# New order of all engines in a gated attention and expert block, with the setup put where its results are used

## The diff under test

Four things. (1) The order of every engine is new, with other banks for TensorE's steps; the steps and how many rounds a group needs for them (the numbers behind +) stay nearly as they were, and the rounds are cut at another place. (2) The input rows of the first group are loaded ahead of the weights. (3) Ahead of the rounds GpSimd fills `half` and the value buffer of X, and VectorE the two stack buffers of X; GpSimd fills those of S in the first group's X.lo.q step. (4) The setup results are computed in steps of the first group: `b2g` in X.ln, `b1e` between X.at and X.w1, `qkw` in S.ln, each with a semaphore of its own.

```diff
@@ -71,29 +71,29 @@
 
 ORDER = {
     "PE": """
-        X.s1.3.1+2@2 S.s2.0.0+4@4 M.e1.w2+5@0 S.s2.0.1+4@2 S.s2.1.0+4@6 X.xk+1@5 X.nmT+2@4 X.xnT+1@2 S.s2.1.1+4@0
-        S.s2.2.0+4@4 S.pv.0+4@3 S.v+3@7 S.s2.2.1+4@0 S.pv.1+4@6 S.s2.3.0+4@4 S.s2.3.1+4@0 S.pv.2+4@2 S.tk+3@5
-        X.s2.0.0+2@3 S.pv.3+4@1 S.tq+3@0 X.s2.0.1+2@5 M.e2.l3+5@3 X.xq+1@2 X.s2.1.0+2@6 S.wo+4@1 M.e3.out+5@5
-        M.e0.out+5@0 X.s2.1.1+2@3 X.pv.0+2@1 X.s2.2.0+2@6 M.e2.out+5@3 X.s2.2.1+2@4 X.pv.1+2@2 X.s2.3.0+2@6
-        X.s2.3.1+2@0 M.e1.out+5@4 X.pv.2+2@3 X.pv.3+2@7 S.xfT+4@5 S.s1.0.0+3@0 S.s1.0.1+3@6 M.e3.down+4@2 X.w1.0+2@5
-        S.s1.1.0+3@0 X.w1.1+2@3 S.s1.1.1+3@4 S.s1.2.0+3@6 X.w2+2@1 X.xv+1@0 X.s1.0.0+1@4 M.e3.up+4@2 X.s1.0.1+1@6
-        M.e0.up+4@4 X.s1.1.0+1@2 S.s1.2.1+3@0 S.s1.3.0+3@6 X.s1.1.1+1@4 M.e2.l1+4@2 S.s1.3.1+3@0 M.e1.w1+4@6 S.nmT+3@0
-        S.hT+2@3 M.e2.l2+4@0 X.s1.2.0+1@6 X.s1.2.1+1@4 S.qk.0+2@2 S.qk.1+2@3 X.s1.3.0+1@0 S.gate+4@7""",
+        S.pv.2+4@3 M.e3.out+5@2 X.s2.1.0+2@5 X.s2.1.1+2@3 S.pv.3+4@1 X.pv.0+2@0 X.s2.2.0+2@5 X.s2.2.1+2@3 X.pv.1+2@7
+        X.s2.3.0+2@0 M.e0.up+5@5 X.pv.2+2@4 X.s2.3.1+2@0 X.xnT+1@7 S.wo+4@3 X.pv.3+2@4 X.xq+1@2 M.e2.l3+5@0
+        S.s1.0.0+3@5 S.s1.0.1+3@3 M.e0.out+5@7 M.e2.out+5@6 M.e1.out+5@2 X.w1.0+2@0 S.s1.1.0+3@6 X.w1.1+2@5
+        S.s1.1.1+3@3 S.s1.2.0+3@1 S.xfT+4@0 X.w2+2@5 M.e2.l1+4@6 X.xv+1@1 S.s1.2.1+3@2 X.s1.0.0+1@6 M.e1.w1+4@4
+        S.s1.3.0+3@6 S.s1.3.1+3@1 M.e3.down+4@0 S.gate+4@7 X.s1.0.1+1@4 S.v+3@1 X.s1.1.0+1@6 S.hT+2@0 S.nmT+3@3
+        X.s1.1.1+1@1 X.s1.2.0+1@6 X.s1.2.1+1@4 S.qk.0+2@0 S.qk.1+2@2 X.s1.3.0+1@0 X.s1.3.1+1@3 M.e2.l2+4@6 X.nmT+1@4
+        M.e3.up+4@1 M.e1.w2+4@4 S.s2.0.0+3@6 S.s2.0.1+3@0 S.s2.1.0+3@2 X.xk@6 S.s2.1.1+3@4 S.pv.0+3@7 S.s2.2.0+3@0
+        S.s2.2.1+3@2 S.pv.1+3@5 S.s2.3.0+3@0 X.s2.0.0+1@2 S.tk+2@4 S.tq+2@7 X.s2.0.1+1@0 S.s2.3.1+3@5""",
     "ACT": """
-        M.e1.w1+4 M.e2.l2+4 S.qk.0+2 S.qk.1+2 S.sq+2 S.s2.0.0+3 S.s2.0.1+3 X.hi.k X.nmT+1 S.s2.1.0+3 S.s2.1.1+3
-        S.s2.2.0+3 X.xnT S.s2.2.1+3 S.s2.3.0+3 S.s2.3.1+3 S.hi.k+2 X.s2.0.0+1 S.hi.q+2 S.v+2 X.s2.0.1+1 S.ge+4
-        M.e2.l3+4 X.hi.q X.s2.1.0+1 X.s2.1.1+1 S.ss+3 X.s2.2.0+1 X.s2.2.1+1 X.s2.3.0+1 X.s2.3.1+1 S.xfT+3 M.e3.down+3
-        X.w1.0+1 X.w1.1+1 M.e3.up+3 X.xv M.e0.up+3 M.e2.l1+3 S.nmT+2 S.hT+1""",
+        S.qk.1+2 S.sq+2 M.e2.l2+4 X.nmT+1 M.e3.up+4 S.ge+4 S.s2.0.0+3 S.s2.0.1+3 S.s2.1.0+3 X.hi.k S.s2.1.1+3
+        S.s2.2.0+3 S.s2.2.1+3 S.s2.3.0+3 X.s2.0.0+1 S.hi.k+2 X.s2.0.1+1 S.s2.3.1+3 S.hi.q+2 X.s2.1.0+1 X.s2.1.1+1
+        X.s2.2.0+1 X.s2.2.1+1 X.s2.3.0+1 X.s2.3.1+1 X.xnT M.e0.up+4 S.ss+3 X.hi.q M.e2.l3+4 X.w1.0+1 X.w1.1+1 S.xfT+3
+        M.e2.l1+3 X.xv M.e1.w1+3 M.e3.down+3 S.v+2 S.hT+1 S.nmT+2 S.qk.0+1""",
     "DVE": """
-        M.e0.out+5 X.pv.0+2 M.e2.out+5 X.pv.1+2 M.e1.out+5 X.pv.2+2 X.pv.3+2 X.at+2 S.s1.0.0+3 S.s1.0.1+3 S.s1.1.0+3
-        S.s1.1.1+3 S.s1.2.0+3 S.fin+4 X.w2+2 X.s1.0.0+1 S.ln+2 X.s1.0.1+1 X.s1.1.0+1 S.s1.2.1+3 S.s1.3.0+3 S.s1.3.1+3
-        S.nm+3 X.s1.1.1+1 X.ln X.s1.2.0+1 X.s1.2.1+1 X.s1.3.0+1 S.gate+4 X.s1.3.1+1 X.nm+1 S.g1+4 M.e1.w2+4 X.r.k
-        S.qkn+2 S.pv.0+3 S.pv.1+3 S.r.k+2 S.pv.2+3 S.pv.3+3 S.at+3 S.r.q+2 S.g2+4 X.r.q S.wo+3 M.e3.out+4""",
+        X.w2+2 S.ln+2 X.s1.0.0+1 S.s1.2.1+3 S.s1.3.0+3 S.s1.3.1+3 S.gate+4 S.nm+3 X.s1.0.1+1 X.s1.1.0+1 X.s1.1.1+1
+        X.s1.2.0+1 X.s1.2.1+1 S.g1+4 X.s1.3.0+1 X.s1.3.1+1 X.nm+1 S.qkn+2 M.e1.w2+4 X.ln X.r.k S.pv.0+3 S.pv.1+3
+        S.g2+4 S.r.k+2 S.pv.2+3 S.r.q+2 S.pv.3+3 X.pv.0+1 S.at+3 X.pv.1+1 M.e3.out+4 X.pv.2+1 S.wo+3 X.pv.3+1 X.at+1
+        X.r.q S.s1.0.0+2 S.s1.0.1+2 M.e0.out+4 M.e2.out+4 M.e1.out+4 S.s1.1.0+2 S.s1.1.1+2 S.s1.2.0+2 S.fin+3""",
     "POOL": """
-        S.hn+2 X.xn S.lo.k+2 S.lo.q+2 X.lo.k X.lo.q S.xf+3 S.xl+2 X.xb""",
+        S.lo.k+3 S.lo.q+3 X.lo.k+1 S.xf+4 X.lo.q+1 S.xl+3 X.xb+1 S.hn+2 X.xn""",
...
@@ -121,7 +121,7 @@
 
 ORDER, LATE_BY, BANK = read_order()
 LAST = GROUPS + max(LATE_BY.values()) - 1
-CLEARED = 11
+CLEARED = 9
 
 
...
@@ -317,9 +320,6 @@
 
         @block.sync
         def _(sp):
-            sp.dma_start(ew[:], early).then_inc(early_in, 16)
-            sp.dma_start(cw[:], consts).then_inc(consts_in, 16)
-
             def put(stage, o, src, slots):
                 for s in slots:
                     sp.dma_start(stackT[stage, o][s::SLOT_ROWS, :, :], src[:]).then_inc(sems[f"{stage.lower()}_p{o}"], 16)
@@ -332,6 +332,9 @@
                         sp.wait_ge(sems["x_xb"], now.at("x_xb", 1, back=1))
                     sp.dma_start(x_in[:].rearrange("p b d -> p (b d)"),
                                  x[:, now.g * GT:(now.g + 1) * GT]).then_inc(sems["x_load"], 16)
+                    if now.first():
+                        sp.dma_start(ew[:], early).then_inc(early_in, 16)
+                        sp.dma_start(cw[:], consts).then_inc(consts_in, 16)
                     if now.had():
                         sp.wait_ge(made["X", ("xk",)], now.use("X", ("xk",), back=1))
                         sp.wait_ge(made["X", ("xv",)], now.use("X", ("xv",), back=1))
@@ -375,18 +378,17 @@
 
         @block.gpsimd
         def _(pool):
-            n = 0
-            for s in "XS":
-                fills = [(v_nat[s][:], 0.0)]
-                fills += [(stackT[s, "k"][:], 1.0), (stackT[s, "q"][:], 0.0)]
-                fills += [(v_nat[s][:, :, one:one + 1], 1.0) for one in (16, 49)]
+            def fill(n, *fills):
+
                 for to, value in fills:
                     pool.memset(to, value).then_inc(cleared, 1)
                     n += 1
                     pool.wait_ge(cleared, n)
-            pool.memset(half[:], -0.5).then_inc(cleared, 1)
-            pool.wait_ge(cleared, CLEARED)
-            pool.wait_ge(setup, 3)
+
+            def values(s):
+                return [(v_nat[s][:], 0.0)] + [(v_nat[s][:, :, one:one + 1], 1.0) for one in (16, 49)]
+
+            fill(0, (half[:], -0.5), *values("X"))
 
             def emit(now, stage, step):
                 kind, pre = step[0], stage.lower()
@@ -424,6 +428,8 @@
                     pool.wait_ge(sems[f"{pre}_mid"], now.at(f"{pre}_mid", n))
                     pool.tensor_tensor(lo[stage, o][:], left[stage, o][:], mid[stage, o][:], ALU.subtract
                                        ).then_inc(sems[f"{pre}_lo"], 1)
+                    if now.first() and (stage, o) == ("X", "q"):
+                        fill(4, *values("S"), (stackT["S", "k"][:], 1.0), (stackT["S", "q"][:], 0.0))
                 elif (stage, kind) == ("S", "hn"):
                     ch = Chain(sems, "s_hs", now)
                     var = s_mv[:, :, 1]
@@ -487,8 +493,6 @@
         def _(sc):
             sc.wait_ge(early_in, 16)
             sc.activation(tg[:], ew[:, E_AT["gx"][0]:E_AT["gf"][1]], ACT.Tanh).then_inc(gates, 1)
-            sc.wait_ge(late_in, 16)
-            sc.wait_ge(setup, 3)
 
             def v_view(stage):
                 return v_nat[stage][:].rearrange("m r (p c) -> m r p c", p=2)[:, :, :, 0:HD]
...
@@ -557,7 +567,7 @@
                     if now.apart(stage, ("pv", GB - 1)):
                         sc.wait_ge(made[stage, ("pv", GB - 1)], now.use(stage, ("pv", GB - 1), back=1))
                     if now.first():
-                        sc.wait_ge(cleared, CLEARED)
+                        sc.wait_ge(cleared, 4 if stage == "X" else CLEARED)
                     sc.copy(v_view(stage), src[0:n].rearrange("m (r p d) -> m r p d", p=2, d=HD)
                             ).then_inc(taken[stage, step], 1)
                 elif (stage, kind) == ("S", "ss"):
@@ -592,14 +602,8 @@
 
         @block.vector
         def _(dve):
-            dve.wait_ge(early_in, 16)
-            dve.wait_ge(late_in, 16)
-            dve.wait_ge(gates, 1)
-            dve.tensor_scalar(b2g[:], e_("b2"), tg[:, 0:1], None, ALU.mult).then_inc(setup, 1)
-            dve.tensor_tensor(qkw[:], l_("qnw"), l_("knw"), ALU.mult).then_inc(setup, 1)
-            dve.wait_ge(biased, 1)
-            dve.tensor_tensor(b1e[:], psum[:, 0:2], e_("b1"), ALU.add).then_inc(setup, 1)
-            dve.wait_ge(setup, 3)
+            dve.memset(stackT["X", "k"][:], 1.0).then_inc(cleared_x, 1)
+            dve.memset(stackT["X", "q"][:], 0.0).then_inc(cleared_x, 1)
 
             def layer_norm(ch, src, stat, mv):
                 for b in range(GB):
@@ -662,6 +666,10 @@
                     if now.had():
                         dve.wait_ge(sems["x_xs"], now.at("x_xs", 3, back=1))
                     layer_norm(Chain(sems, "x_ln", now), x_in, x_stat, x_mv)
+                    if now.first():
+                        dve.wait_ge(early_in, 16)
+                        dve.wait_ge(gates, 1)
+                        dve.tensor_scalar(b2g[:], e_("b2"), tg[:, 0:1], None, ALU.mult).then_inc(b2_ready, 1)
                 elif kind == "r":
                     o = step[1]
                     n = 1 + (o == "q")
...
@@ -722,6 +732,9 @@
                     dve.transpose(attT[stage][:], att[stage][:]).then_inc(ch.sem, 1)
```

(41 more changed lines are left out.)

## The computation

```python
x = x + tanh(g_xattn[0]) * xattn(layernorm(x), ctx_768, ...)   # stage X: 16 heads of 8 channels
x = x + tanh(g_ffn[0]) * ffn(layernorm(x), ...)                # stages S and M

def xattn(x, y, Wq, bq, Wk, bk, Wv, bv, W1, b1, W2, b2):
    ...
    attn = softmax(einsum('bnhd,bmhd->bhnm', q, k) * scale)
    out = einsum('bhnm,bmhd->bnhd', attn, v).reshape(B, N, IMAGE_DIM)
    return relu(out @ W1 + b1) @ W2 + b2

def ffn(x, ...):
    h = rms(x, n1_w)
    q, k, v = rms(heads(wq), qn_w), rms(heads(wk), kn_w), heads(wv)
    ...                                       # causal softmax attention, wo, residual
    ao = ao.at[:, :, :32].set(0.0)
    x = x + ao
    xf = rms(x, n2_w)
    ...                                       # softmax over 4 experts, the top 2 weighted
    o0 = gelu(xf @ e0_up.T) @ e0_down.T
    o1 = silu(xf @ e1_w1.T) * (xf @ e1_w2.T) @ e1_down.T
    o2 = gelu(gelu(gelu(xf @ e2_l1.T) @ e2_l2.T) @ e2_l3.T) @ e2_l4.T
    o3 = gelu(gelu(xf @ e3_down.T) @ e3_up.T) @ e3_out.T
    moe = wts[:, 0:1] * o0 + ... + wts[:, 3:4] * o3
    return x + moe.reshape(B, T, C).at[:, :, :32].set(0.0)
```

## Baseline

| | before |
|---|---|
| time, median of 3 runs | 1084.66 us (1084.51 to 1085.0) |
| the profiled execution | 1084.94 us, span 1083.0 us |
| TensorE (PE) busy | 1005.0 us (93%) |
| VectorE (DVE) busy | 748.3 us (69%) |
| ScalarE (ACT) busy | 641.7 us (59%) |
| GpSimd (POOL) busy | 341.3 us (32%) |
| mean granted clock of TensorE | 0.965 |
| TensorE in the chain of waits | 87% of the span |

### Profiler output for the unedited kernel

The page is one execution under the profiler, slowest core; times in us unless marked ns, Lnnn a source line. Parts: engine busy times, 40 slices in busy tenths (PEclk is TensorE's granted clock), DMA queues, the critical chain, the costliest instruction groups (busy, mean ns, idle before and its releaser), DMA issues.

```text
span 1083.0 us, 30409 instructions
## 1 busy us (share of the span) xinstructions
PE 1005.0 (93%) x12228; PEld 652.3 (60%) x12228; DVE 748.3 (69%) x1747; ACT 641.7 (59%) x861; POOL 341.3 (32%) x623
## 2 busy tenths in 40 slices
PE   2457789999999999999999999999999999999998
PEld 1245465756667575666757575666757575666565
DVE  1335767877777777877777777877777787775653
ACT  1225185748476675848576574848567574847354
POOL 8224334332323434232323433242233423131100
PEclk9567699999999999999999999999999999999999
DMA  3222231221204031221204022220303122201000
GB/s 113 62 62 67 59 90 35 61 74 52 82 7 114 17 82 52 62 72 43 79 18 112 20 64 71 62 72 14 107 18 84 49 62 58 59 14 44 29 12 10
DMA packets 68418, 61.33 MB, mean 57 GB/s; under 512 B 13108, under 2 KB 63924, under 8 KB 68148
## 3 DMA queue, kind: packets, MB, share of 16 engines
q1 hardware_dynamic: 68280, 59.39, 19.6%
HBM read 8.79 MB, written 4.19 MB: 12 GB/s over the span
## 4 chain that ended last, share of the span: by engine, by line
PE 87%; DVE 5%; ACT 3%; POOL 2%; issue 2%; SPq 1%; DMA 0%; DVEq 0%; POOLq 0%; ACTq 0%
PE psum L1033 13%; PE psum L925 11%; PE psum L1014 10%; PE psum L1021 10%; PE psum L912 7%; PE psum L896 6%; PE psum L876 5%; PE psum L956 3%; PE psum L863 3%; PE psum L974 3%; PE psum L962 3%; PE psum L1027 3%; PE psum L943 2%; PE psum L980 2%; PE psum L990 1%
## 5 line engine op out<-in xcount | busy, mean ns | idle before, releaser
L685 DVE TENSOR_REDUCE nmaxS<-psum 128x8 f32<-128x1024 f32 x128 | 150.1, 1212 | 19.7 <-PE psum L876 18.2
L685 DVE TENSOR_REDUCE nmaxX<-psum 128x8 f32<-128x616 f32 x128 | 99.7, 795 | 84.9 <-PE psum L896 83.7
L529 ACT ACTIVATE prob_x<-psum 77x1024 f32<-77x1024 f32 x128 | 127.9, 1018 | 46.6 <-PE psum L912 46.4
L1033 PE MATMUL psum<-xfT,lw 128*128 128x512 f32 x288 | 144.9, 622 | 1.2 <-ACT xfT L576 0.9
L529 ACT ACTIVATE prob_s<-psum 128x1024 f32<-128x1024 f32 x128 | 127.3, 1026 | 22.7 <-PE psum L876 14.7
L588 ACT ACTIVATE act_e<-psum 128x1024 f32<-128x1024 f32 x48 | 49.2, 1024 | 91.7 <-PE psum L1027 80.8
L840 DVE SCALAR_TENSOR_TENSOR fin<-psum,wts,fin 128x96 f32<-128x96 f32 x256 | 63.4, 310 | 54.7 <-PE psum L1014 53.0
L423 POOL CAST midSk<-leftSk 128x512 bf16<-128x512 f32 x16 | 9.8, 611 | 267.3 <-DVE leftSk L680 267.3
L1014 PE MATMUL psum<-lw,act_e 128*128 128x96 f32 x768 | 91.9, 276 | 0.0
L1014 PEld LDWEIGHTS psum<-lw,act_e 128*128 128x128 f32 x768 | 88.3, 192 | 1.6 <-issue 0.5
L464 POOL TENSOR_SCALAR xl<-x,s_small 128x128 f32<-128x128 f32 x64 | 27.9, 449 | 190.6 <-DVE fin L789 190.6
(11 more groups left out here) (165 smaller groups left out, 1937.5 us busy)
## 6 DMA issues: line engine op xcount, KB each, us to landing
stackTXq<-hiXq SPq DMA_DIRECT2D x48, 128.0 KB, 2.4
stackTSk<-hiSk SPq DMA_DIRECT2D x48, 128.0 KB, 2.4
stackTSq<-hiSq SPq DMA_DIRECT2D x48, 128.0 KB, 2.5
x_in<-x_rows SPq DMA_DIRECT2D x16, 256.0 KB, 2.8
stackTXq<-midXq SPq DMA_DIRECT2D x32, 128.0 KB, 2.4
stackTSk<-midSk SPq DMA_DIRECT2D x32, 128.0 KB, 2.5
stackTSq<-midSq SPq DMA_DIRECT2D x32, 128.0 KB, 2.4
result<-fin SPq DMA_DIRECT2D x16, 256.0 KB, 2.4
```

What stands on the lines that cost most here:

```text
L529: sc.activation(prob[stage][0:n, b % 2, u, :], src[0:n, :], ACT.Exp, scale=SCALE).then_inc(taken[stage, step], 1)
L685: dve.tensor_reduce(nmax[stage][:, b, :, 4 * u:4 * u + 4], src.rearrange("n (p c) -> n p c", p=2)[:, :, 0:4 * n] .rearrange("n p (i m) -> ...
L1033: ins = pe.matmul(dst[:, c * GT:(c + 1) * GT], w[:, c * P:(c + 1) * P], xfT[:], start=True, stop=True)
```

## A guess before measuring

The prediction took TensorE, busy almost without a gap from 160 us on, to bound the kernel, with the pipeline filling before that. Its terms summed as 1084.7 - 12 - 18 + 6, about 1061 us, range 1041 to 1078.

## Timing with the edit

Faster: a run takes 3.0% less time than it did.

The kernel takes 1052.25 us (median of 4 runs, 1051.16 to 1053.44) against 1084.59 us before: ratio 0.9701, interval 0.9685 to 0.9718, 32.3 us less. The profiled execution has a span of 1049.3 us, 33.7 us less than before.

The account below looks back on a forecast made before the run.

Parts of the forecast that it names:

- The price of a tiling change: TensorE in the rounds: a change of tiling costs 0.13 to 0.19 us, 1.15 us a round, 18 us in 16.
- The start: Pipeline filling before the rounds: fewer fills first and rows loaded first bring the first transpose at about 11 us, 12 us earlier.
- the filling of S behind X.lo.q: GpSimd's work in group 0: half of the 18.6 us of fills moves there, counted at nothing.
- ScalarE's dense stretch: 16 score steps in about 20 us of TensorE's work, ScalarE needing 16 x 1.02 us plus three copies: 6 us taken off.
- The steady state: The 16 rounds: 18 us gained by fewer tiling changes, less 6 us for ScalarE's packed score steps.

## Review

### Why the prediction was right

**The outcome.** The change took 32.3 us off (1084.59 to 1052.25 us). The main cause is the order: with the new order and the old setup alone the kernel took 1063.98 us, 20.0 us less than the kernel before beside it; the new setup gives the other 11.7. Within the order it is mainly the changes of tiling on TensorE, 64 a round instead of 70: when five of TensorE's steps were moved so that there were 70 again, with everything else of the change kept, the round grew from 60.15 to 61.25 us, against 61.58 before, and the kernel took 1068.93 us. Of these 1.10 us, 0.17 is a wait for a bank that the move itself brought; the other 0.93 is the tilings, out of the 1.43 us by which a round got shorter: 15 us in 16 rounds. Waits give 0.05 us net: one of TensorE for VectorE went (0.27 us a round) and one for ScalarE came (0.22). The last 0.45 us a round, 7 us in all, is shown by no run; 0.2 of it stands in the kernel before ahead of S.nmT, where four matmuls of 512 columns with a change of tiling on one side take 2.03 us from start to start (423.22 to 425.25), against 1.81 in the run with the steps moved (540.16 to 541.97).

**What bounds the kernel.** The forecast said that from 160 us on TensorE alone decides the time. That held for the rounds: between 250 and 850 us it is busy for 596.6 of 600 us before and for 598.3 after, at a granted clock of 1.00, and a move of five of its steps alone moved the whole kernel by 16.7 us. It does not hold for the draining: from 850 us on it is busy for 223.7 of 233 us before, and the chain of waits there also runs through VectorE and ScalarE.

**The price of a tiling change.** It was taken from the trace of before: four matmuls of 512 columns take 1.91 us behind another tiling and 1.72 behind their own, which gave 0.13 to 0.19 us a change, 1.15 us a round and 18 us in all. With six changes put back into the new order a round lost 0.93 us to them, 0.16 each; the old order with five changes left out (1078.43 us in all) saved 0.80 us, 0.16 each, before new waits took 0.64 us a round away. So the price was right, and 16 rounds give 15 us instead of 18. The forecast counted runs of steps (47 to 40) and left the 64 by 64 mask tiling out; with it the count is 70 to 64, and only by this count do the two runs give one price (by runs of steps it would be 0.09 and 0.13). The Trainium skill, TensorEngine Tiling (Array Packing), Key Properties, says that changing the tiling mode drains TensorE; the trace agrees in that the steps on both sides of a change take longer, by 0.16 us in all.

**The start.** The forecast was 12 us, because the first normalised rows would come at about 11 us instead of 22.87. They came at 10.58, and with the old setup put back under the new order the kernel is 11.7 us slower. One reason given beside it was incomplete: the filling of S behind X.lo.q was to cost nothing because group 0 waits there for DMA, TensorE and VectorE. With the new setup under the old order it does cost: the filling holds up the next load, VectorE's normalisation and with it group 0's row maxima, and the first X.w1 starts at 58.8 us, 7.0 earlier than before instead of 13.9. It is free after the change only because VectorE's order normalises the next group behind the maxima.

**ScalarE's dense stretch.** This is the term that was mis-sized: 6 us were taken off because 16 exps of 1.02 us and three copies fall into some 20 us of TensorE's work, so that X.s2.0.0 would come half a microsecond too soon. Measured: X.s2.0.0 waits for nothing that the trace shows, and ScalarE itself waits for scores in that stretch. What does come too soon is X.xk, which takes over a bank of S.s2.0.0 behind the first of these exps: 0.22 us a round, 3.5 us in 16; this hangs on the first exp of the stretch and on the step put behind it, not on the sum of the 16. The steady state was forecast at 18 - 6 = 12 us and gave 23 (16 x 1.43, that wait included), so the forecast of 1061 us was 9 us too high. Against the forecast the tilings gave 3 us less, the wait for ScalarE took 2.5 us less, the wait for VectorE that went gave 4 us and had been counted at nothing, and 7 us stay open. That the sum without ScalarE's term, 1084.7 - 12 - 18 = 1055 us, comes within 3 us of the result is in part luck.

**What was not the cause.** ScalarE's busy time fell by 41.7 us (641.7 to 600.0), 33 us of it by 26 table loads of 1.28 us less (92 to 66), since the new order has fewer changes between functions. It was not TensorE's limit before or after, apart from the 0.22 us a round ahead of X.xk. Nor does the clock account for it: the mean granted clock was 0.965 in the profiled execution of before and 0.98 after, but of eight runs of the kernel before three took 1083.1 to 1085.4 us at 0.964 to 0.967, four 1083.2 to 1084.6 us at 0.978 to 0.979, and one 1080.0 us at 0.982.

### What to carry to other kernels

When TensorE is busy without a gap and works in several tilings, count the changes of tiling in a round and read their price from start to start in its timeline: the same matmuls inside a run, behind a change, and between two. Then put like steps together, and watch the banks: a step moved past a single neighbour can bring its reader, and with it the next owner of its bank, too close, and three joins in the old order lost 0.64 of 0.80 us to that. Such waits can be too short for a view of waits; the starts in the timeline show them. Setup is best put behind the first loads and next to its first use, but whether a fill that is put into the rounds is free depends on what the engines behind it have in their order.

### What was not expected of the hardware

A small VectorE operation can last as long as a GpSimd fill beside it. `b2g` (128 x 128) took 3.23 us with the old setup, from 11.86 to 15.09 us, while GpSimd's fill ran from 11.49 to 15.01 us; after the change, with no fill beside it, it took 0.25 us:

```profile
6.72 0.25 DVE L672 TENSOR_SCALAR b2g<-ew,tg 128x128 f32<-128x128 f32 x1
```

The Trainium skill, SBUF — State Buffer, section on the two separate sides, says that one pair of ports is shared by GpSimd and VectorE, and that a GpSimd operation or a VectorE operation in a 2-port perf mode gets it for a whole instruction while the other blocks. The two ends within 0.1 us of each other agree with that; that `b2g` runs in such a mode is not shown, and no run here separates this from other reasons. It cost nothing before, since GpSimd's fills ended later still.
